# Attention and FFN in one loop: another order of the FFN's steps, and q and k from 128 + 64 features

**Trace summary.** The page is one execution under the profiler, slowest core; times in us unless marked ns, Lnnn a source line. Parts: engine busy times, 40 slices in busy tenths (PEclk is TensorE's granted clock), DMA queues, the critical chain, the costliest instruction groups (busy, mean ns, idle before and its releaser), DMA issues. The chain is left out here.

```text
span 3797.6 us, 85002 instructions
## 1 busy us (share of the span) xinstructions
PE 3344.7 (88%) x28408; PEld 2829.5 (75%) x28408; DVE 2506.4 (66%) x7207; ACT 1487.4 (39%) x3633; POOL 1589.2 (42%) x3853
## 2 busy tenths in 40 slices
PE   4999999999999999967999997788888888888886
PEld 3888888888888888755666665678778778777775
DVE  4787888888887666656777776555555555555554
ACT  2333333334333334312222222355455454455454
POOL 3555555555555555514555554322222222222222
PEclk8999999999999999978999999787887787878786
DMA  3111111111111111000111112000000000000000
GB/s 81 37 39 38 38 38 38 38 34 34 36 38 39 37 37 38 22 27 21 33 32 31 31 31 63 16 21 21 21 21 21 21 20 20 22 21 21 21 21 17
DMA packets 242041, 117.26 MB, mean 31 GB/s; under 512 B 139380, under 2 KB 240244, under 8 KB 241876
## 3 DMA queue, kind: packets, MB, share of 16 engines
q1 hardware_dynamic: 241972, 116.37, 12.5%
HBM read 80.82 MB, written 29.04 MB: 29 GB/s over the span
## 5 line engine op out<-in xcount | busy, mean ns | idle before, releaser
L475 PE MATMUL bank<-a_xf_t,a_w_gu 96*128 96x256 f32 x1568 | 378.8, 385 | 7.2 <-ACT a_xf_t L758 0.7
L1953 POOL TENSOR_TENSOR c_r<-c_mv,c_eps 128x1 f32<-128x1 f32 x98 | 18.7, 190 | 768.9 <-DVE c_mv L2037 768.9
L475 PEld LDWEIGHTS bank<-a_xf_t,a_w_gu 96*128 96x128 f32 x1568 | 284.3, 191 | 51.2 <-DVE a_gated L953 18.7
L1276 PE MATMUL bank<-b_w,b_y_t 96*128 96x384 f32 x784 | 290.7, 493 | 1.5 <-ACT b_y_t L1336 1.5
L1317 ACT ACTIVATE b_gelu<-b_z 128x384 f32<-128x384 f32 x196 | 102.4, 523 | 451.7 <-DVE b_z L1443 451.7
L1715 PE MATMUL bank<-c_y_t,c_w_q 96*128 96x128 f32 x1176 | 260.0, 406 | 0.5 <-ACT c_y_t L1899 0.5
L2091 DVE RECIPROCAL c_inv<-bank 128x12 f32<-128x12 f32 x98 | 22.8, 233 | 356.2 <-PE bank L1844 356.2
L1715 PEld LDWEIGHTS bank<-c_y_t,c_w_q 96*128 96x128 f32 x1176 | 243.7, 312 | 1.4 <-ACT c_y_t L1899 0.9
L529 PE MATMUL bank<-a_w_tok,a_pixels 128*128 128x192 f32 x1176 | 205.3, 332 | 34.8 <-DVE keep L939 33.6
L529 PEld LDWEIGHTS bank<-a_w_tok,a_pixels 128*128 128x128 f32 x1176 | 194.2, 194 | 39.8 <-DVE keep L939 33.6
L999 DVE TENSOR_TENSOR a_scores<-bank,a_mask 128x384 f32<-128x384 f32 x392 | 190.6, 548 | 41.6 <-PE bank L487 41.4
(11 more groups left out here) (314 smaller groups left out, 8574.6 us busy)
## 6 DMA issues: line engine op xcount, KB each, us to landing
residual<-a_h_new SPq DMA_DIRECT2D x49, 192.0 KB, 2.1
b_h_in<-residual SPq DMA_DIRECT2D x98, 96.0 KB, 1.9
residual<-b_h_new SPq DMA_DIRECT2D x98, 96.0 KB, 1.7
c_h_in<-residual SPq DMA_DIRECT2D x196, 48.0 KB, 2.1
c_h_res<-residual SPq DMA_DIRECT2D x196, 48.0 KB, 2.1
out<-c_h_new SPq DMA_DIRECT2D x196, 48.0 KB, 1.9
a_pixels<-pixels SPq DMA_DIRECT2D x14, 588.0 KB, 4.6
a_at_query<-a_line SPq DMA_DIRECT2D x98, 64.0 KB, 1.9
```

The costliest lines, as they stand in the source:

```text
L475: last = pe.matmul(gu_p[j % 2][:, part * N2:(part + 1) * N2], w_gu[:, k, part, j * 128:(j + 1) * 128], xf_t[:, k, :], start=(k == 0), stop ...
L1276: last = pe.matmul(up_p[half], y_t[:, p, k, :], w1[:, k, half * HALF:(half + 1) * HALF], start=(k == 0), stop=(k == KT - 1))
```

**Timings so far.**

| what | value |
|---|---|
| median of the executions | 3795.52 us |
| profiled execution: its own time, its span | 3799.46 us, 3797.6 us |
| TensorE matmul, busy share of the span | 88% |
| VectorE, GpSimd, ScalarE, busy shares | 66%, 42%, 39% |
| stretch 3000 to 3600 us (this loop): matmul, VectorE, ScalarE, GpSimd busy | 520.33, 323.18, 298.31, 131.74 us of 600 |
| the same stretch, TensorE clock granted | 0.81 |
| stretch 0 to 2180 us (the stages before), clock granted | 0.97 |
| ScalarE loading a function table in this loop | 1283 ns each, 47 for gelu and 46 for exp |

**Task.**

```python
def _L1_attn_ref(x, Wq, bq, Wk, bk, Wv, bv, Wout, bout):   # 12 heads of 16, over the 64 images
    q = (x @ Wq.T + bq) * SCALING
    k = x @ Wk.T + bk
    v = x @ Wv.T + bv
    ...
    scores = jnp.einsum('bqd,bkd->bqk', q, k)
    probs = jax.nn.softmax(scores, axis=-1)
    attn = jnp.einsum('bqk,bkd->bqd', probs, v)
    return attn.transpose(1, 0, 2).reshape(T, B, E) @ Wout.T + bout

def _L1_ffn_ref(x0, w1, b1, alpha_w1, alpha_a1, w2, b2, alpha_w2, alpha_a2):
    xq = _quant_act(x0, alpha_a1)                # round(clip(x / a, -8, 7))
    x1 = jnp.einsum('bsd,hd->bsh', xq, _quant_w(w1, alpha_w1))
    x1 = jax.nn.gelu(x1 * alpha_w1 * alpha_a1.mean() + b1, approximate=False)
    hq = _quant_act(jnp.clip(x1, -10.0, 10.0), alpha_a2)
    x2 = jnp.einsum('bsh,dh->bsd', hq, _quant_w(w2, alpha_w2))
    return x2 * alpha_w2 * alpha_a2.mean() + b2

h = h + _L1_attn_ref(_layernorm(h), ...)
h = h + _L1_ffn_ref(_layernorm(h), ...)
```

**Modification.** The 192 features of q, k and v are split as 128 + 64 where they were 96 + 96. The 64-row weights of q and k lie in one tile, q's on rows 0 to 63 and k's on rows 64 to 127; the normed tokens' last 64 features are written twice, by GpSimd, so that they lie on both halves after the transposition. ScalarE's scaling of the hidden values is gone: VectorE clips them straight after gelu, by levels computed otherwise, and GpSimd scales and rounds. Clip and rounding move to the first half of the next turn, the quantizing of `xq` to the second half; the down product goes ahead of the FFN's transposition, the up products go behind `v`, and the last addition moves from VectorE to GpSimd. The up and down products get banks 6 and 7 in place of shares of 1 and 5.

```diff
-        up_p = [bank[1], bank[2], bank[1]]
+        up_p = [bank[6], bank[1], bank[2]]
-        down_p = bank[5][:, 0:2 * D]...
+        down_p = bank[7][:, 0:2 * D]...
@@ TensorE
-            def project_qk(n, p, w, to, done):
-                for g_ in range(HG):
-                    for k in range(KT):
-                        last = pe.matmul(to[:, g_ * 128:(g_ + 1) * 128], w[:, k, g_, :], y_t[:, p, k, :],
-                                         start=(k == 0), stop=(k == KT - 1))
-                last.then_inc(done, 1)
+            def project_qk(n, p, g_):
+                to = [b_[:, g_ * 128:(g_ + 1) * 128] for b_ in (q_p, k_p)]
+                pe.matmul(to[0], w_q[:, g_, :], y_t[:, p, 0, :], start=True, stop=False)
+                pe.matmul(to[1], w_k[:, g_, :], y_t[:, p, 0, :], start=True, stop=False)
+                lasts = [pe.matmul(to[i], w_qk[64 * i:64 * i + KB, g_, :], y_t[64 * i:64 * i + KB, p, 1, :],
+                                   start=False, stop=True) for i in range(2)]
+                if g_ == HG - 1:
+                    lasts[0].then_inc(q_done, 1)
+                    lasts[1].then_inc(k_done, 1)
...
@@ TensorE, scores
-                            if i == 0 and j == 1 and d[5]:
+                            if i == 0 and j == 2 and d[4]:
+                                pe.wait_ge(gelu_ready, (d[4][0] - 1) * HJ + 2)
+                            if i == 0 and j == 3 and d[5]:
                                 pe.wait_ge(o_ready, d[5][0])
...
                     if s1:
                         pe.wait_ge(yt_copied, s1[0])
                         if i == 0 and d[4]:
                             pe.wait_ge(gelu_ready, d[4][0] * HJ)
-                        project_qk(*s1, w_q, q_p, q_done)
+                        project_qk(*s1, 0)
                     if s4:
                         (the output projection)
                     if s1:
-                        project_qk(*s1, w_k, k_p, k_done)
+                        project_qk(*s1, 1)
+                        project_qk(*s1, 2)
...
@@ order of the FFN's steps on TensorE, second half of a turn
-  xq transposed, q, out, k, y transposed, probs transposed, up(0), v, up(1), down, probs x v, up(2)
+  q k out q k, y transposed, probs transposed, down, xq transposed, v, up(0), up(1), probs x v, up(2)
@@ ScalarE
-                    if i == 0 and d[4]:
-                        rescale(*d[4], 0)
...
-                    if i == 0 and d[4]:
-                        rescale(*d[4], 1)
@@ GpSimd
-                        tt(r[:, p:p + 1], r[:, p:p + 1], power[:, 0:1], ALU.pow).then_inc(r_ready, 1)
+                        steps_p.link(pool, tt(r[:, p:p + 1], r[:, p:p + 1], power[:, 0:1], ALU.pow))
+                        ts(y[:, 128:256].rearrange("p (u x) -> p u x", u=2),
+                           h_in[:, p, 128:D].unsqueeze(1).broadcast_to([128, 2, KB]), mv[:, p, 0:1], r[:, p:p + 1],
+                           ALU.subtract, ALU.mult).then_inc(r_ready, 1)
...
-                    if i == 1 and d[4]:
-                        ts(hq[:, p], g[:, p], 1.0, -ROUND, ALU.mult, ALU.add).then_inc(hq_ready, 1)
+                    if i == 0 and d[4]:
+                        q_steps.begin(pool)
+                        q_steps.link(pool, ts(g[:, p], g[:, p], means[:, 3:4], ROUND, ALU.mult, ALU.add))
+                        ts(hq[:, p], g[:, p], 1.0, -ROUND, ALU.mult, ALU.add).then_inc(hq_ready, 1)
+                    if i == 1 and d[4]:
+                        pool.wait_ge(o_ready, n)
+                        tt(h_new[:, p], o[:], f_hb[:, p], ALU.add).then_inc(hn_ready, 1)
@@ VectorE: clip moves from i == 1 to i == 0, f_y and xq from i == 0 to i == 1 (before h_mid),
@@ the scaling of the down product to before v, the division by the softmax sums to the end of each half
```

More of the change, by code:

```diff
@@ L1502, in phase_c @@
         ident = sb("ident", [128, 128])
-        w_q = sb("w_q", [KP, KT, HG, 128])
-        w_k = sb("w_k", [KP, KT, HG, 128])
-        w_v = sb("w_v", [KP, KT, 2, D // 2])
+        KB = D - 128
+        w_q = sb("w_q", [128, HG, 128])
+        w_k = sb("w_k", [128, HG, 128])
+        w_qk = sb("w_qk_rest", [128, HG, 128])
+        w_v = sb("w_v", [128, 2, D // 2])
+        w_v_rest = sb("w_v_rest", [KB, 2, D // 2])
         w_out = sb("w_out", [KP, KT, D])
@@ L1516, in phase_c @@
         r = sb("r", [128, 2])
-        y = sb("y", [128, D])
-        y_t = sb("y_t", [KP, 2, KT, 128])
+        y = sb("y", [128, 256])
+        y_t = sb("y_t", [128, 2, 2, 128])
         q_t = sb("q_t", [128, 2, HG, 128])
@@ L1562, in phase_c @@
         at_p = bank[3][:KP, 256:256 + KT * 128].rearrange("p (k n) -> p k n", k=KT)
-        yt_p = bank[0][:KP, 0:KT * 128].rearrange("p (k n) -> p k n", k=KT)
+        yt_p = bank[0][:, 0:2 * 128].rearrange("p (k n) -> p k n", k=2)
         xt_p = bank[0][:, :].bitcast(BF16)[:KP, 0:KT * N2].rearrange("p (k n) -> p k n", k=KT)
         q_p, k_p = bank[1][:, 0:HG * 128], bank[2][:, 0:HG * 128]
-        up_p = [bank[1], bank[2], bank[1]]
+        up_p = [bank[6], bank[1], bank[2]]
         pt_p = [bank[4][:, 0:3 * 128], bank[5][:, 0:3 * 128]]
-        down_p = bank[5][:, 0:2 * D].rearrange("p (c d) -> p c d", c=2)
+        down_p = bank[7][:, 0:2 * D].rearrange("p (c d) -> p c d", c=2)
         v_p = bank[3][:, 0:D]
@@ L1613, in phase_c @@
         f_steps = Steps(s("ffn_ln_steps_on_gpsimd"))
+        q_steps = Steps(s("hidden_scaled"))
         f_mv_ready = s("ffn_ln_stats")
@@ L1620, in phase_c @@
         gelu_ready = s("gelu_ready")
-        scaled = s("hidden_scaled")
         clipped = s("hidden_clipped")
@@ L1629, in phase_c @@
         loads = [
-            (ident[:], t["ident"]), (w_q[:], t["w_q"]), (w_k[:], t["w_k"]), (w_v[:], t["w_v"]),
+            (ident[:], t["ident"]),
             (w_out[:], t["w_out"]), (b_qk[:, 0, :], t["b_q"]), (b_qk[:, 1, :], t["b_k"]),
@@ L1633, in phase_c @@
         ] + [(b_v[64 * o_:64 * o_ + 64, b, :], t["b_v"][o_].partition_broadcast(64)) for o_ in range(2) for b in range(B)]
+        for to, rest, of in ((w_q, w_qk[0:KB], t["w_q"]), (w_k, w_qk[KB:128], t["w_k"]), (w_v, w_v_rest[:], t["w_v"])):
+            loads += [(to[0:KP], of[:, 0]), (to[KP:128], of[0:128 - KP, 1]), (rest, of[128 - KP:KP, 1])]
         f_loads = [
@@ L1705, in project_v @@
                 for b in range(B):
-                    for k in range(KT):
-                        last = pe.matmul(v_p[64 * o:64 * o + 64, b * 96:(b + 1) * 96],
-                                         y_t[:, p, k, 64 * b:64 * b + 64], w_v[:, k, o, :],
-                                         start=(k == 0), stop=(k == KT - 1))
-                return last
-            def project_qk(n, p, w, to, done):
-                for g_ in range(HG):
-                    for k in range(KT):
-                        last = pe.matmul(to[:, g_ * 128:(g_ + 1) * 128], w[:, k, g_, :], y_t[:, p, k, :],
-                                         start=(k == 0), stop=(k == KT - 1))
-                last.then_inc(done, 1)
+                    to, tokens = v_p[64 * o:64 * o + 64, b * 96:(b + 1) * 96], slice(64 * b, 64 * b + 64)
+                    pe.matmul(to, y_t[:, p, 0, tokens], w_v[:, o, :], start=True, stop=False)
+                    last = pe.matmul(to, y_t[0:KB, p, 1, tokens], w_v_rest[:, o, :], start=False, stop=True)
+                return last
+            def project_qk(n, p, g_):
[7 more added lines that the diff above has]
+                    lasts[1].then_inc(k_done, 1)
             def up(two):
@@ L1752, in body @@
                         last.then_inc(at_done, 1)
[L1753 to L1765, removed]
                     if s1:
@@ L1784, in body @@
                         reuse(pe, a_ready, n, 4)
[L1785 to L1788, removed]
+                        pe.transpose(yt_p[:, 0, :], y[:, 0:128], ident[:])
+                        last = pe.transpose(yt_p[:, 1, :], y[:, 128:256], ident[:])
                         last.then_inc(yt_done, 1)
@@ L1795, in body @@
                             pe.wait_ge(diff_ready, s2[0])
-                        elif i == 0 and d[5]:
-                            pe.wait_ge(o_ready, d[5][0])
                         for half in range(2):
@@ L1804, in body @@
                             last.then_inc(pt_done, 1)
-                    if i == 1 and d[3]:
[L1807 to L1814, removed]
+                    if i == 1 and d[4]:
+                        n, p = d[4]
+                        pe.wait_ge(hq_ready, n)
+                        if s2:
+                            pe.wait_ge(diff_ready, s2[0])
+                        else:
+                            reuse(pe, o_ready, n, 1)
+                        for c in range(2):
+                            for j in range(HJ):
+                                last = pe.matmul(down_p[:, c, :], hq[:, p, j, c * 128:(c + 1) * 128], q2[:, j, :],
+                                                 start=(j == 0), stop=(j == HJ - 1))
```

(122 more changed lines are left out.)

**After the run.** The kernel now needs 3.0% more time.

The changed kernel took 3912.51 us (median of 4 executions, 3903.87 to 3922.85) against 3799.02 us for the kernel before, run beside it: 1.030 times the time, 95% interval 1.0268 to 1.0332. The forecast was 3630 us. The profiled execution has a span of 3914.1 us.

What follows compares the result with a forecast made beforehand. TensorE sets the pace at 28.2 us a couple; new waits of 3.2 us cancel the removed ones. Left are 2.0 us from q and k and 1.4 us from the clock: 3.4 us, 165 us for 49 couples, giving 3630 us, range 3535 to 3725.

Steps and rivals of the forecast that it cites:

- 2.0 us a couple to be saved on q and k: q and k on TensorE: 12 matmuls of 128 rows and 6 overlapping pairs replace 24, saving a quarter of 4.12 us.
- the overlap of the scores' matmuls as the model of the pairs: q and k: the 64-row pairs were assumed to overlap as the scores do, 48 matmuls in 1.10 us.
- 1.4 us a couple to be gained from shorter stretches at the low clock: TensorE's clock in the loop: less time at the low clock, an estimated gain of 1.4 us a couple.
- TensorE's waits for the quantized hidden values, for the quantized input of the FFN and for the scaled FFN output: TensorE in the loop: waits of 61.4, 49.8 and 40.5 us go, together 151.7 us, 3.2 us a couple.
- the new waits cancel the old: TensorE in the loop: 3.2 us a couple of new waits cancel the removed waits.
- The wait for the chain of gelus: Before the next q: a 4.7 us table load and gelu chain against 4.1 us of TensorE work, 0.6 us waited.
- the y transposition, charged 0.8 us: The y transpose on TensorE now waits for VectorE, perhaps 0.8 us.
- The wait for the copied probabilities: After q: ScalarE's copies and exp table load, 4.2 us against 2.4 us of TensorE work, 1.8 us once a couple.
- The forecast's way to a slower kernel: Waits return in full, pairs don't overlap, k runs at q's pace, about 1.7 us more a couple: 3880 us; slower 0.07.

Runs made afterwards that it cites:

- run 48: Not a follow-up run: "run" is a verb here; the scores issue 48 matmuls of one row count in a row, in 1.10 us.

**Why the forecast was wrong.**

Forecast were 3630 us and a faster kernel; measured were 3912.5 us against 3799.0 us before.

**The main cause.** Splitting 192 features as 128 + 64 makes TensorE change between 128-row and 64-row matmuls 14 times a tile, and each change holds up the next weight load. With 96 + 96 features in the new order the kernel took 3593.2 us; with 128 + 64 it took 3912.5 us, 319 us or 6.5 us a couple more. In the old order of steps the split alone took 4086.6 us against 3793.9 us, 293 us more. Zero weights that fill the 64-row matmuls up to 128 rows, with the order unchanged, gave 3596.1 us; the same 64-row matmuls sorted so that 4 changes remain gave 3600.6 us. Waiting for other engines is not the cause: TensorE's waits in the loop fell from 205 to 109 us while the kernel became slower. The Trainium skill, page "TensorEngine Tiling (Array Packing)", section "Key Properties", says that a change of tiling mode, and not of the tile alone, drains TensorE; the runs agree for the change of row count, and the page has no duration.

**The size of it.** At the high clock `v` went from 1.19 to 2.46 us a tile with 8 changes, 0.16 us each, and the stretch from the first matmul of q to the transposition of the normed tokens `y`, with 6 changes, from 3.33 us (96 + 96, same order) to 3.74 us. That is 2 x (1.27 + 0.41) = 3.4 us a couple. The other 3.1 us go with the clock: 0.75 granted with 128 + 64 against 0.87 with 96 + 96. With the two largest waits around it removed from both kernels (the one for the attention's residual sum, the other for the copied probabilities) the changes still cost 290 us (3679.2 against 3388.9 us), at 0.89 against 0.98. That short stops by themselves keep the clock low is the reading of these runs; such stops without any other difference were not tried.

**The step that failed: 2.0 us a couple to be saved on q and k.** The forecast let 24 matmuls a tile become 12 with 128 rows and 6 pairs of 64 rows, and took a quarter of their 4.12 us off, with the overlap of the scores' matmuls as the model of the pairs. The overlap holds: side by side, twelve recorded 64-row matmuls took 0.87 us, on the same rows 1.54 us. What the step left out is what stands between the pairs. The scores run 48 matmuls of one row count in a row; the pairs stood between 128-row matmuls, and the changes ate the gain: at the high clock 0.41 us a tile were lost (3.74 against 3.33 us), 0.8 us a couple, where 2.0 us were to be saved. Even sorted, with 2 changes, the stretch took 3.31 us. The 4.12 us were also partly time at 1.2 GHz (granted clock 0.59 in the stretch where q took 2.54 us); with 96 + 96 at the high clock q and k take 3.33 us less 0.65 us for the output projection, 2.7 us a tile, and a quarter of that is 1.3 us a couple.

**The term that was missing: `v`.** The forecast had none for it; its count of matmuls stays the same. It lost 2.5 us a couple at the high clock, and sorting `v` alone gave 158 us back, sorting q and k alone 82 us.

**The clock had the wrong sign.** The forecast had 1.4 us a couple to be gained from shorter stretches at the low clock; granted were 0.75 after against 0.81 before.

**What held: the order of the FFN's steps.** TensorE's waits for the quantized hidden values, for the quantized input of the FFN and for the scaled FFN output were to go, 151.7 us in the loop before, and they went. The new order with 96 + 96 features gave 3593.2 us against 3793.9 us, 4.1 us a couple; the split then took 6.5 us back. The forecast had 1.4 us for this part, net, all of it from the clock. It was too small: with the order alone TensorE's waits in the loop fell from 205 to 150 us, where the forecast had the new waits cancel the old, and the granted clock rose from 0.81 to 0.87.

**The new waits.** The wait for the chain of gelus was charged 0.6 us a couple and came to 1.2 us in the whole loop; the y transposition, charged 0.8 us, did not wait from 2400 us on. The wait for the copied probabilities was charged 1.8 us a couple; in the changed kernel it did not show, because another wait came first: `v` waited 92.1 us for the attention's residual sum, which VectorE now computes behind the FFN's statistics and clip, and whose input shares `v`'s PSUM bank. That wait was not forecast. Once it was moved away in the kernel with 96 + 96, the charged wait appeared at 1.66 us a couple, and the total stayed (3597.1 against 3593.2 us). With both removed the kernel took 3388.9 us: the two waits and the low clock behind them were worth 204 us there. The forecast's way to a slower kernel, 3880 us, was that waits return in full, the pairs do not overlap and k runs at the low clock. The waits did not return in full and the pairs did overlap; the low clock came, but with the changes of row count. That 3880 us lies near the measured time is luck.

**What to carry to other kernels.**

Before splitting a contraction into unequal parts, count how often TensorE will go from one row count to another: here each change in `v` cost 0.16 us at the high clock against equal parts and 0.25 us against the sorted order, and equal parts (96 + 96), or zero rows up to 128, cost nothing of the kind. If unequal parts are needed, sort the matmuls by row count; with both waits removed the sorted kernel was still 50 us above equal parts (3438.5 against 3388.9 us). When a wait is removed without gain, look for the next wait in the same place; it was the second removal that paid (3597 to 3389 us), and with it the clock rose from 0.85 to 0.98.

**What was not expected of the hardware.**

A matmul made larger with zeros can be faster in its surroundings: 128 rows in place of 64 took `v` from 2.46 to 1.20 us. One wait of 1.66 us a couple was followed by a granted clock of 0.60 over the next 8 us, after 1.00 ahead of it; a loop with 78.3 us of such waits (0.85 granted) took 208 us longer than one without (0.98). Two 64-row matmuls on different halves of the rows do run side by side, 0.87 against 1.54 us for twelve. The Trainium skill, page "TensorE: Matmul & The Clock Gate", section "The mechanism", says that matmuls in different row groups overlap; the trace agrees.
